# Gram products alternate between the row halves; copies write the double sum's layout without relayout transfers

### Which function is being tuned?

```python
emb = tables[jnp.arange(26)[None, :], inputs]          # 2048 x 26 x 64
lz = emb.reshape(B, 26 * 64) @ lin_w + lin_b           # 2048 x 256
delta = jnp.einsum('bfe,of->boe', emb, inner_w)        # 2048 x 256 x 64
lp = jnp.sqrt(jnp.sum(delta * delta, axis=-1))         # 2048 x 256
h = jax.nn.relu(jnp.concatenate([lz, lp], 1) @ w1 + b1)  # 2048 x 32
y = jax.nn.sigmoid(h @ w2 + b2)                        # 2048 x 1
```

### Which lines change?

The Gram products of a step now come from both row halves in turn and fill two banks each, four steps to a tile. ScalarE and VectorE both copy from every step, two of its four rows each, and write the 26 x 26 blocks in four groups of features on partitions 0, 32, 64 and 96, directly into `pairs`; `diag` and the four transfers are gone. The transposed blocks share one bank (there were two), and the linear products stand between transpositions and behind the Gram products. `ww` and `outer` take the padded layout with zeros. Ahead of the loop, the indices of tiles 1 to 15 come in four transfers after `lin_w`, and small weights are loaded from ScalarE's queue. The core of the diff:

```diff
--- before
+++ after
...
-    STEPS = P // STEP_B
-    GRAMS = 3
+    STEPS = HB // STEP_B
+    GRAMS = 2
...
-        diag = [sb(f"diag{s}", [F, L * Q, P]) for s in range(BUF)]
-        pairs = [sb(f"pairs{s}", [K, Q, P]) for s in range(BUF)]
+        pairs = [sb(f"pairs{s}", [P, Q, P]) for s in range(BUF)]
...
-        turned = [bank(f"turned{i}") for i in range(2)]
-        gram = [bank(f"gram{i}") for i in range(GRAMS)]
+        turned = bank("turned")
+        gram = [ctx.enter_context(nc.psum_tensor(f"gram{i}", [P, 2, BANK], fp32)) for i in range(GRAMS)]
...
             sp.dma_start(inner_sb[:, :, 0:F], inner_w.rearrange("(p h) f -> p h f", h=OH)).then_inc(inner_loaded, 16)
-            for t in range(1, TILES):
-                load_indices(sp, 0, slice(t, t + 1), idx_loaded[1])
-                load_indices(sp, 1, slice(t, t + 1), idx_loaded[1])
             sp.dma_start(lin_sb[:, :, :], lin_dram).then_inc(lin_loaded, 16)
-            sp.dma_start(w1_sb[:, :, :].rearrange("p (c h) n -> p c h n", h=OH),
-                         w1.rearrange("(c p h) n -> p c h n", p=P, h=OH)).then_inc(small_loaded, 16)
-            sp.dma_start(lin_b_sb[:, :], lin_b.rearrange("(p h) -> p h", h=OH)).then_inc(small_loaded, 16)
-            sp.dma_start(b1_sb[:, :], b1.rearrange("(p o) -> p o", o=1)).then_inc(small_loaded, 16)
-            sp.dma_start(w2_sb[0:HID, :], w2).then_inc(small_loaded, 16)
-            sp.dma_start(w2_sb[HID:HID + 1, :], b2.rearrange("(p o) -> p o", o=1)).then_inc(small_loaded, 16)
-
-            for t in range(TILES):
-                s = t % BUF
-                sp.wait_ge(diag_kept[0], (t + 1) * STEPS // 2)
-                sp.wait_ge(diag_kept[1], (t + 1) * STEPS // 2)
-                if t >= BUF:
-                    sp.wait_ge(square_done, t - BUF + 1)
-                for l in range(L):
-                    sp.dma_start(pairs[s][l * F:(l + 1) * F, :, :],
-                                 diag[s][0:F, l * Q:(l + 1) * Q, :]).then_inc(relaid[s], 16)
+            for fh in range(2):
+                for h in range(2):
+                    sp.dma_start(idx_raw[fh * HB:(fh + 1) * HB, 1:, h, :],
+                                 idx_dram[:, 1:, h, fh * FH:(fh + 1) * FH]).then_inc(idx_loaded[1], 16)
...
+            def turn(t, k):
+                s, n = t % BUF, t * NB + k
+                pe.wait_ge(gathered[s][k], (t // BUF + 1) * len(BLOCKS[k]) * 2 * 16)
+                if n >= 1:
+                    pe.wait_ge(xt_kept[(k - 1) % 2], (n - 1) // 2 + 1)
+                for i, c in enumerate(BLOCKS[k]):
+                    last = nc.tensor.transpose(turned[:, i * P:(i + 1) * P],
+                                               emb[s][:, c, :, :].rearrange("p h e -> p (h e)"), ident[:, :])
+                last.then_inc(tile_turned, 1)
+
+            def linear(t, k):
+                s = t % BUF
+                for f in [u * FH + c for c in BLOCKS[k] for u in range(2)]:
                     for h in range(2):
                         rows = slice(h * E, (h + 1) * E)
                         nc.tensor.matmul(head[h][0:HID, 0:HB], fold[rows, f, :], xt[s][rows, :, f],
                                          start=(f == 0), stop=False)
 
-                pe.wait_ge(relaid[s], (use + 1) * L * 16)
-                if t == 0:
-                    pe.wait_ge(ww_ready, Q)
-                    pe.wait_ge(bias_ready, 1)
+            pe.wait_ge(pads_zero, 2)
+            pe.wait_ge(fold_kept[0], 1)
+            pe.wait_ge(fold_kept[1], 1)
+            pe.wait_ge(ww_ready, Q)
+            pe.wait_ge(bias_ready, 1)
+            for t in range(TILES):
+                s = t % BUF
+                turn(t, 0)
+                turn(t, 1)
+                linear(t, 0)
+                turn(t, 2)
+                linear(t, 1)
+                turn(t, 3)
+                pe.wait_ge(xt_kept[1], (t + 1) * NB // 2)
+                for step in range(STEPS):
+                    n = t * STEPS + step
+                    if n >= GRAMS:
+                        pe.wait_ge(pairs_kept[0], n - GRAMS + 1)
+                        pe.wait_ge(pairs_kept[1], n - GRAMS + 1)
+                    for g in range(GROUPS):
+                        b0 = step * STEP_B + g * QUAD
+                        for h in range(2):
+                            rows = slice(h * E, (h + 1) * E)
+                            last = nc.tensor.matmul(gram[n % GRAMS][:, h, g * K:(g + 1) * K],
+                                                    xt[s][rows, b0:b0 + QUAD, :].rearrange("p b f -> p (b f)"),
+                                                    xt[s][rows, b0:b0 + QUAD, 0:F],
+                                                    start=True, stop=True)
+                    last.then_inc(gram_done, 1)
+                linear(t, 2)
+                linear(t, 3)
...
+                pe.wait_ge(pairs_kept[0], (t + 1) * STEPS)
+                pe.wait_ge(pairs_kept[1], (t + 1) * STEPS)
                 for oh in range(OH):
                     for q in range(Q):
                         last = nc.tensor.matmul(sums[:, oh * P:(oh + 1) * P], ww[:, q, oh, :], pairs[s][:, q, :],
                                                 start=(q == 0), stop=(q == Q - 1))
                 last.then_inc(square_done, 1)
...
+        def keep_pairs(copy, t, step, quads):
+            n = t * STEPS + step
+            src = gram[n % GRAMS][:, :, 0:GROUPS * K].rearrange("p h (g b f) -> p h g b f", g=GROUPS, b=QUAD)
+            for j in quads:
+                first = step * STEP_B + j
+                for l in range(L):
+                    nf = min(Q, F - l * Q)
+                    dst = pairs[t % BUF][l * SLOTS:l * SLOTS + F, 0:nf, :].rearrange("p f (h b) -> p h b f", h=2)
+                    last = copy(dst[:, :, first:first + STEP_B - j:QUAD, :],
+                                src[j * SLOTS:j * SLOTS + F, :, :, j, l * Q:l * Q + nf])
             return last
...
             load_indices(act, 1, slice(0, 1), idx_loaded[0])
+            act.dma_start(w1_sb[:, :, :].rearrange("p (c h) n -> p c h n", h=OH),
+                          w1.rearrange("(c p h) n -> p c h n", p=P, h=OH)).then_inc(small_loaded, 16)
+            act.dma_start(lin_b_sb[:, :], lin_b.rearrange("(p h) -> p h", h=OH)).then_inc(small_loaded, 16)
+            act.dma_start(b1_sb[:, :], b1.rearrange("(p o) -> p o", o=1)).then_inc(small_loaded, 16)
+            act.dma_start(w2_sb[0:HID, :], w2).then_inc(small_loaded, 16)
+            act.dma_start(w2_sb[HID:HID + 1, :], b2.rearrange("(p o) -> p o", o=1)).then_inc(small_loaded, 16)
...
-                for step in range(0, STEPS, 2):
+                    act.wait_ge(square_done, t - BUF + 1)
+                for step in range(STEPS):
                     act.wait_ge(gram_done, t * STEPS + step + 1)
-                    keep_diagonal(nc.scalar.copy, s, t * STEPS + step).then_inc(diag_kept[0], 1)
+                    keep_pairs(nc.scalar.copy, t, step, range(0, 2)).then_inc(pairs_kept[0], 1)
...
+            dve.wait_ge(idx_loaded[1], 4 * 16)
+            rows_of(slice(1, TILES), 1)
...
```

More of the change, by code:

```diff
@@ L86, in product_network_kernel @@
         inner_sb = sb("inner_sb", [P, OH, L * Q])
[L87 to L90, removed]
+        inner_rows = sb("inner_rows", [P, OH, L, SLOTS])
+        inner_cols = sb("inner_cols", [P, OH, Q, L, SLOTS])
+        outer = sb("outer", [P, OH, P])
+        ww = sb("ww", [P, Q, OH, P])
         lin_sb = sb("lin_sb", [P, FH, O])
@@ L131, in product_network_kernel @@
         gram_done = sem("gram_done")
-        diag_kept = [sem("diag_kept_act"), sem("diag_kept_dve")]
-        relaid = [sem(f"relaid{s}") for s in range(BUF)]
+        pairs_kept = [sem("pairs_kept_act"), sem("pairs_kept_dve")]
         square_done = sem("square_done")
@@ L210, in _ @@
                 last = nc.tensor.transpose(
-                    gram[0][0:K, oh * P:(oh + 1) * P],
+                    gram[0][:, 0, oh * P:(oh + 1) * P],
                     inner_rows[:, oh, :, :].rearrange("p l f -> p (l f)"), ident[:, :])
@@ L218, in _ @@
                     last = nc.tensor.transpose(
-                        gram[1 + q % 2][0:K, oh * P:(oh + 1) * P],
+                        gram[1][:, q % 2, oh * P:(oh + 1) * P],
                         inner_cols[:, oh, q, :, :].rearrange("p l f -> p (l f)"), ident[:, :])
@@ L227, in _ @@
             pe.wait_ge(lin_loaded, 16)
+            pe.wait_ge(outer_kept, 1)
             for i in range(LIN_BANKS):
@@ L233, in _ @@
                         col = (k % 2 * OH + oh) * P
-                        last = nc.tensor.transpose(turned[i % 2][:, col:col + P], lin_sb[:, k, oh::OH], ident[:, :])
+                        last = nc.tensor.transpose(gram[0][:, i % 2, col:col + P], lin_sb[:, k, oh::OH], ident[:, :])
                 last.then_inc(lin_turned, 1)
@@ L293, in _ @@
                 pe.wait_ge(lp_ready, t + 1)
-                for h in range(2):
-                    for oh in range(OH):
+                for oh in range(OH):
```

(35 more changed lines are left out.)

### Where does the old version spend its time?

One profiled execution on the slowest core, in us unless ns is written; L12 is line 12 of the kernel. 1 busy time (PEld: TensorE's weight loads), 2 busy tenths in 40 slices (PEclk: granted clock), 3 DMA queues, 4 the chain that ended last, 5 costly groups with the idle time before them and its releaser, 6 DMA issues.

```text
span 550.7 us, 8733 instructions
## 1 busy us (share of the span) xinstructions
PE 418.7 (76%) x3654; PEld 386.7 (70%) x3654; DVE 135.1 (25%) x373; ACT 134.2 (24%) x324; POOL 393.9 (72%) x424
## 2 busy tenths in 40 slices
PE   0089996889797888796786959868696875949587
PEld 0059895879696777795685849768595865849576
DVE  1240132313130414141211314021131411213131
ACT  0020142314130505141302213031231412113141
POOL 6777777777777777777777777777777777777700
PEclk9999999655857677968565665757656595676758
DMA  2532222222222222222232222213222121222201
GB/s 25 99 90 27 26 41 41 55 27 29 54 34 48 28 55 27 55 33 50 27 55 27 55 26 27 55 27 55 26 55 27 26 55 27 55 27 48 34 5 29
DMA packets 23065, 22.20 MB, mean 40 GB/s; under 512 B 13042, under 2 KB 14706, under 8 KB 23026
## 3 DMA queue, kind: packets, MB, share of 16 engines
q0 software_dynamic: 13312, 13.66, 19.0%
q1 hardware_dynamic: 9570, 7.98, 5.3%
q10 hardware_dynamic: 144, 0.01, 0.0%
HBM read 15.64 MB, written 0.01 MB: 28 GB/s over the span
## 4 chain that ended last, share of the span: by engine, by line
POOL 71%; issue 23%; PE 3%; DMA 1%; SPq 0%; DVE 0%; POOLq 0%; ACT 0%; DVEq 0%
POOL emb L200 71%; PE gram L273 2%; PE sums L290 1%; DMA emb<-in_L_rec_tables_dram,idx_row 0%; DMA idx_raw<-in_r_inputs_dram 0%; DMA pairs<-diag 0%; SPq L175 0%; POOLq L62 0%; DVE diag L313 0%; PE head L296 0%; PE turned L254 0%; DVE square L419 0%; ACT lp L350 0%; PE sums L301 0%; DVE hid L425 0%
## 5 line engine op out<-in xcount | busy, mean ns | idle before, releaser
L200 POOL DMA_INDIRECT emb<-in_L_rec_tables_dram,idx_row x416 | 392.9, 945 | 128.7 <-issue 126.5
L273 PE MATMUL gram<-xt 64*128 64x104 f32 x1024 | 156.4, 419 | 12.3 <-ACT xt L307 6.5
L273 PEld LDWEIGHTS gram<-xt 64*128 64x128 f32 x1024 | 151.7, 312 | 17.3 <-ACT xt L307 8.2
L313 DVE COPY diag<-gram 26x104 f32<-26x104 f32 x256 | 85.4, 334 | 99.5 <-PE gram L273 96.9
L313 ACT COPY diag<-gram 26x104 f32<-26x104 f32 x256 | 85.5, 334 | 90.6 <-PE gram L273 88.3
L281 PE MATMUL head<-xt,fold 64*32 64x64 f32 x1664 | 94.6, 284 | 0.0
L281 PEld LDWEIGHTS head<-xt,fold 64*32 64x32 f32 x1664 | 90.3, 136 | 2.9 <-issue 2.9
L290 PE MATMUL sums<-pairs,ww 104*128 104x128 f32 x448 | 70.9, 332 | 19.4 <-DMA pairs<-diag 19.4
L290 PEld LDWEIGHTS sums<-pairs,ww 104*128 104x128 f32 x448 | 67.8, 243 | 23.7 <-DMA pairs<-diag 23.7
L254 PE MATMUL turned<-ident,emb 128*128 128x128 f32 x208 | 47.6, 383 | 44.4 <-DMA emb<-in_L_rec_tables_dram,idx_row 40.6
L254 PEld LDWEIGHTS turned<-ident,emb 128*128 128x128 f32 x208 | 33.7, 192 | 54.3 <-DMA emb<-in_L_rec_tables_dram,idx_row 47.5
(11 more groups left out here) (35 smaller groups left out, 55.8 us busy)
## 6 DMA issues: line engine op xcount, KB each, us to landing
emb<-in_L_rec_tables_dram,idx_row POOLq DMA_INDIRECT x416, 2.7
pairs<-diag SPq DMA_DIRECT2D x64, 91.0 KB
lin_sb<-in_L_rec_lin_w_dram SPq DMA_DIRECT2D x1, 1664.0 KB
idx_raw<-in_r_inputs_dram SPq DMA_DIRECT2D x31, 6.5 KB, 2.2
w_sb<-in_L_rec_w_dram SPq DMA_DIRECT2D x1, 64.0 KB
inner_sb<-in_L_rec_inner_w_dram SPq DMA_DIRECT2D x1, 26.0 KB, 2.4
idx_raw<-in_r_inputs_dram ACTq DMA_DIRECT2D x1, 6.5 KB, 2.5
lin_b_sb<-in_L_rec_lin_b_dram SPq DMA_DIRECT2D x1, 1.0 KB
```

Source lines behind the costliest of these rows:

```text
L200: nc.gpsimd.indirect_dma_start(emb[s][:, c, h, :], None, table_rows, bass.IndirectOffsetOnAxis(ap=idx_row[:, t, h, c:c + 1], axis=0)).then ...
L273: last = nc.tensor.matmul(gram[n % GRAMS][:, g * K:(g + 1) * K], xt[s][rows, b0:b0 + QUAD, :].rearrange("p b f -> p (b f)"), xt[s][rows, b ...
L313: last = copy(diag[s][0:F, 0:F, first + j:first + STEP_B:QUAD].rearrange("p f g -> p g f"), gram[n % GRAMS][j * SLOTS:j * SLOTS + F, 0:GRO ...
```

### How fast was the old version?

| what | value |
|---|---|
| median of 3 runs | 552.66 us |
| the profiled execution's own time, and its span | 552.48 us, 550.7 us |
| busy: TensorE, GpSimd, VectorE, ScalarE | 76%, 72%, 25%, 24% |
| chain that ended last: GpSimd, issue, TensorE, transfers | 71%, 23%, 3%, 1% |
| granted TensorE clock, mean | 0.721 of full speed |

### What did the forecast say?

GpSimd's gathers were taken to bound the kernel, leaving gain only behind the last one: 5.5 to 6 us saved, about 0.5 and about 2 us given back, net about 2.8, so 549.9 us, 8 in 10 between 547.6 and 551.7.

### Did it help?

Faster: a run takes 0.87% less time than it did.

The changed kernel took 547.93 us (median of 4 runs, 547.41 to 547.96) against 552.58 us before: ratio 0.9913, 95% interval 0.99 to 0.9926, so 4.65 us faster. The traced execution took 547.41 us with a span of 545.6 us; the three others had spans of 546.1 us, at a mean granted clock of 0.703 to 0.709 against 0.740 in the traced one; where in the kernel they lost the 0.5 us was not recorded.

A forecast was written before the change was run, and what follows sets the result against it.

The forecast's parts named there:

- GpSimd bounds all but the end: Whole kernel: 416 gathers, 392.9 us busy, hide fifteen tiles' Gram products and copies; the change pays only behind the last gather.
- The feared stall: First tile: transpositions waiting for linear products and one bank hold the third tile's gathers by 5 us, giving 555 us.
- The saving of 5.5 to 6 us: Behind the last gather: sums start 10 to 11 us after the first Gram product instead of 16.30.
- some 8.3 us of copies that set the pace: Behind the last gather: eight copies per engine in each of four steps, 255 ns each, some 8.3 us with gaps.
- What would be given back, about 2.5 us: Last tile: about 0.5 us for a later last transposition, about 2 us for TensorE waiting and sums at lower clock.
- the first term: Before the last tile's Gram products: linear products and the single transposition bank delay the last transposition, about 0.5 us.
- The second term: Last tile's sums: TensorE waits more and sums may run at a lower clock, 4.99 us instead of 3.39; about 2 us.

### Why was the prediction nearly right, and where its size was off?

**The main cause.** The time fell from 552.58 to 547.93 us because, behind the last gather, the sums could start 10.85 us after the first Gram product instead of 16.30. TensorE's own products got shorter there, by Gram products of alternating halves and by 64 of 104 linear instructions that run earlier, and the copies no longer need the relayout transfers behind them. Before, TensorE itself needed 15.96 us for Gram and linear products (10.05 + 5.91), and the copies, which wait for the Gram products, ended with their four transfers only some 0.4 us later. After, the direct copies ended 10.70 us and TensorE's products 10.85 us behind the first product. With only the direct copies kept, the halves in the old order and all linear products behind the Gram products, the kernel took 552.27 us, the same as the kernel before timed beside it (552.34 us): removing the transfers alone buys nothing. With the transfers put back alone it took 550.62 us: TensorE's shorter order, with the copies shared anew between the two engines, buys 1.72 us alone. With the linear products behind the Gram products alone it took 550.39 us, with the halves one after the other alone 549.76 us. Undone singly, the three parts cost 2.69, 2.46 and 1.83 us, together 6.98 us where the whole gain is 4.65 us. The two parts of TensorE's order lie on one path and add up (2.46 + 1.83 us singly, 4.34 us both); the transfers lie on a path beside it, and their price is not to be added to those.

**GpSimd bounds all but the end: right.** Its 416 gathers kept their pace (392.7 us busy, 126.2 us issue; before 392.9 and 126.5), and its idle total stayed at 128.7 us. The feared stall, in which the first tile's transpositions hold up the third tile's gathers, did not come: the fold's 104 instructions began at 26.39 us instead of 41.03, the first tile's last transposition was done before 58 us, and those gathers were due near 69 us. The fold of the kernel before, whose end the prediction put at 62.20 us from a timeline that ended there, lasted until 63.27 us, which changes nothing in this. Before, then after:

```profile
41.03 22.24 PE L241 MATMUL head<-w_sb,linT 128*128 128x32 f32 x104
26.39 22.24 PE L225 MATMUL head<-w_sb,linT 128*128 128x32 f32 x104
```

**The saving of 5.5 to 6 us: right, 5.45 us (16.30 - 10.85), with luck in one of its terms.** The prediction added 1.5 to 2.5 us for the first step's products to some 8.3 us of copies that set the pace. Measured were 2.15 us (526.50 to 528.65) and 8.55 us of copies, 240 to 250 ns each against an estimate of 255; that path ended at 10.70 us. The Gram products were put at 5 to 6 us from the 57 ns of the linear ones, but took 7.91 us (3.75 + 4.16), 117 to 130 ns each at a granted clock of 0.50. So TensorE's path, 2.40 us of linear products included, did not hide behind the copies as the prediction had it; it was luck that it ended only 0.15 us behind them. In the tile before, whose Gram products began at 1.00 and took 64 to 102 ns each, the copies did set the pace, and the sums started 9.88 us behind the first product. In the last tile the chain that ended last goes through the copies for the first half and through TensorE for the rest:

```profile
526.50 2.06 PE gram L271 x16
...
528.65 0.25 DVE pairs L310
...
530.52 0.24 DVE pairs L310
...
530.90 2.04 PE gram L271 x16
...
533.01 2.04 PE gram L271 x16
...
535.05 2.33 PE head L245 x40
537.38 3.59 PE sums L283 x28
```

Copies end in that chain with the first step's; from 530.90 on TensorE's own instructions follow one another to the sums.

**What would be given back, about 2.5 us: this is the term that was mis-sized.** The prediction took 0.5 us for the later start of the Gram products and about 2 us for a waiting TensorE and sums at a lower clock, reckoned from a tile whose sums took 4.99 us at 0.66. By its own terms the gain would have been 3.0 to 3.5 us (5.5 to 6 less 2.5); it wrote 2.8. Counted from the last gather's start, the Gram products began 0.39 us later in the traced execution (526.50 - 522.38 against 526.34 - 522.61), so the first term was about right; the gathers themselves ended 0.23 us sooner, by chance as far as is known: over the six traces the last one began between 522.38 and 522.64 us. The line of that gather before:

```profile
522.61 0.94 POOL L200 DMA_INDIRECT emb<-in_L_rec_tables_dram,idx_row  x1 [0.31 <-issue]
```

The second term was the wrong one: the sums took 3.61 us at 0.93 against 3.39, so 0.22 us instead of 2. The span is 5.1 us shorter (550.7 to 545.6); the medians differ by 4.65 us, so the untraced executions gave back some 0.4 us more. TensorE had worked almost without a gap since 530.90, and the clock rose as the sums began. The price itself is real: in other tiles of the same execution the sums took up to 4.99 us, and with the transfers put back TensorE idled 3.71 us ahead of the last sums, which then ran at 0.54 and took 6.07 us. The Trainium skill ("TensorE: Matmul & The Clock Gate", "HAM oscillation — how this bites in real kernels") describes the array falling back to half rate behind a wait for a transfer; the trace of that run agrees, with 0.94 ahead of the wait's end and 0.54 behind it.

**Open.** Why three executions had spans 0.5 us longer than the traced one was not tried; their mean granted clock was lower (0.703 to 0.709 against 0.740), but the clock at their sums is not known. Each half writes a PSUM bank of its own, so alternating halves also means alternating banks; which of the two makes the Gram products faster was not separated.

### What carries over to other kernels?

Where the end of a kernel waits for two paths of equal length, find both before changing either: work that is removed from one shows in the time only when the other gets shorter too, and a part tried alone can look worthless (552.27 us) though it is worth 2.69 us beside the others. If one path waits for pieces of the other, as the copies here wait for Gram products, start with the one that is waited for: it paid 1.72 us here before the transfers were gone. Work behind a last transfer that needs only earlier data can be moved ahead of it: 64 of 104 linear instructions moved so were worth 2.46 us, the 0.3 to 0.4 us by which they delay the Gram products already taken off. A wait in front of matmuls is paid twice if the granted clock falls in it, so look at the clock of the stretch behind the wait, not only at the wait.

### What did the hardware show that was not expected?

Linear products take the same time at either clock level, while Gram products follow the clock in either order. So the 57 ns of the linear products were no measure for alternating Gram products. Lines of the windows view: first 32 Gram products one half after the other, then 32 alternating ones, then 40 linear products, each time at 1.00 (2.4 GHz) and at 0.50 (1.2 GHz). The lines come from the run with the halves one after the other (1 and 2), the changed kernel (3, 4 and 6) and the run with the transfers put back (5):

```profile
58.03:60.77 2.74, 2.74 (x32) 2.57 (x32) 0.99 (x4) 0.98 (x5) 1.97 (x3) 1.00 0.21 25
526.72:531.69 4.97, 4.97 (x32) 4.71 (x32) 1.77 (x7) 1.79 (x8) 0.00 (x0) 0.50 0.00 0
494.21:496.25 2.04, 2.04 (x32) 1.86 (x32) 0.75 (x3) 0.76 (x3) 1.43 (x3) 1.00 0.21 28
526.50:530.25 3.75, 3.75 (x32) 3.49 (x32) 1.51 (x7) 1.54 (x7) 0.00 (x0) 0.50 0.00 0
531.36:533.74 2.38, 2.38 (x42) 2.11 (x40) 1.21 (x5) 1.18 (x5) 0.00 (x0) 1.00 0.03 7
534.98:537.38 2.40, 2.40 (x43) 2.21 (x41) 2.10 (x9) 1.94 (x8) 0.00 (x0) 0.50 0.03 7
```

The first three columns are the stretch, its length and TensorE's busy time, and the third from the end is the granted clock. Per instruction that is 86 and 155 ns in the old order, 64 and 117 ns when the halves alternate (1.8 times as long at 0.50 in both), and 60 ns at both levels for linear products. Alternating makes the Gram products 1.3 times faster at either level. The Trainium skill ("TensorE: Matmul & The Clock Gate", "Part 3: Packing small matmuls — row/col tiling") says that a weight load overlaps a running matmul only when the two use different row groups; the gain from alternating agrees with that, though here the PSUM bank alternates too. Why the linear products do not follow the clock is not explained.

One reading needs care. In the first tile of three traces the view gives 1.00 while the Gram products take the time that they take elsewhere at 0.50, in either order: in the kernel before (first line), with the linear products behind (second), and with only the direct copies kept (4.97 us for 32 products). Why is open; a level read from a first tile alone can mislead.

```profile
67.58:77.58 10.00, 10.00 (x66) 9.82 (x68) 3.97 (x12) 4.93 (x15) 7.56 (x9) 1.00 0.21 29
57.47:61.22 3.75, 3.75 (x32) 3.49 (x32) 1.58 (x7) 1.59 (x7) 2.84 (x4) 1.00 0.22 29
```
